# Loads, dense pieces and stores on two DMA queues, in a one-tile loop

**Trace summary.** How to read it: one execution, slowest core, us unless ns; L and a number is a source line. 1 busy time by engine, 2 the same in 40 slices (tenths; PEclk the granted TensorE clock), 3 DMA queues, 4 the chain that set the end, 5 groups by cost and what they waited for, 6 DMA issues and landing times.

```text
span 1211.5 us, 81259 instructions
## 1 busy us (share of the span) xinstructions
PE 825.2 (68%) x36096; PEld 778.2 (64%) x36096; DVE 448.4 (37%) x642; ACT 504.7 (42%) x769; POOL 439.4 (36%) x3206
## 2 busy tenths in 40 slices
PE   4687676766776677766775767667667676776762
PEld 4677666666666666666675757567667666665662
DVE  2344333433433333333333333334343343433331
ACT  2355343433434444443444434434344343443431
POOL 0354333433433334334333333333333433433342
PEclk8899888888989888888888888988898898887986
DMA  9599999979999999999999999999899999999997
GB/s 391 227 396 405 424 414 367 419 296 423 415 358 419 351 420 387 399 416 349 418 386 393 417 361 418 357 403 418 306 423 366 411 424 367 418 354 418 414 365 271
DMA packets 53515, 466.05 MB, mean 385 GB/s; under 512 B 4352, under 2 KB 20736, under 8 KB 20736
## 3 DMA queue, kind: packets, MB, share of 16 engines
q1 hardware_dynamic: 53504, 465.91, 95.6%
HBM read 226.49 MB, written 247.79 MB: 391 GB/s over the span
## 4 chain that ended last, share of the span: by engine, by line
DMA 67%; SPq 21%; PE 6%; issue 3%; POOL 1%; ACT 0%; DVE 0%; POOLq 0%; DVEq 0%
DMA out_dram<-row_buf 65%; SPq L104 16%; SPq L99 5%; PE turned_ps L131 3%; DMA row_buf<-sparse_dram 2%; PE gram_ps L146 2%; SPq L107 1%; POOL row_buf L249 1%; ACT gram L218 0%; DVE gram_rows L181 0%; DVE emb_t L176 0%; SPq L112 0%; ACT emb_t L209 0%; SPq L103 0%; SPq L98 0%
## 5 line engine op out<-in xcount | busy, mean ns | idle before, releaser
L131 PE MATMUL turned_ps<-ident,row_buf 128*128 128x128 f32 x3328 | 516.5, 326 | 333.6 <-DMA row_buf<-sparse_dram 321.5
L249 POOL COPY row_buf<-gram_rows 128x25 f32<-128x25 f32 (+24 forms) x3200 | 438.7, 202 | 755.2 <-DVE gram_rows L181 755.2
L131 PEld LDWEIGHTS turned_ps<-ident,row_buf 128*128 128x128 f32 x3328 | 477.8, 172 | 352.3 <-issue 342.6
L209 ACT COPY emb_t<-turned_ps 128x384 f32<-128x384 f32 x512 | 281.0, 549 | 530.1 <-PE turned_ps L131 529.5
L176 DVE COPY emb_t<-turned_ps 128x512 f32<-128x512 f32 (+1 forms) x512 | 319.2, 643 | 313.7 <-PE turned_ps L131 312.0
L146 PEld LDWEIGHTS gram_ps<-emb_t 128*32 128x32 f32 x32768 | 300.4, 109 | 60.9 <-issue 49.7
L146 PE MATMUL gram_ps<-emb_t 128*32 128x25 f32 x32768 | 314.0, 193 | 32.6 <-issue 15.2
L181 DVE STREAM_TRANSPOSE gram_rows<-gram 128x800 f32<-128x800 f32 x128 | 129.4, 1011 | 430.1 <-ACT gram L218 430.1
L218 ACT COPY gram<-gram_ps 128x400 f32<-128x400 f32 x256 | 222.4, 869 | 148.1 <-PE gram_ps L146 144.2
L209 ACT ACT_TABLE_LOAD x1 | 1.3, 1283 | 9.6 <-PE turned_ps L131 9.6
L192 DVE MEMSET emb_t<- 128x768 f32 x2 | 1.4, 698 | 1.3 <-PEq L262 1.2
## 6 DMA issues: line engine op xcount, KB each, us to landing
out_dram<-row_buf SPq DMA_DIRECT2D x128, 1826.5 KB, 26.1
row_buf<-sparse_dram SPq DMA_DIRECT2D x128, 1664.0 KB, 21.7
out_dram<-dense_dram SPq DMA_DIRECT2D x16, 512.0 KB
```

The costliest lines, as they stand in the source:

```text
L131: last = nc.tensor.transpose(at, row_buf[:, u, f * D:(f + 1) * D], ident[:, :])
L209: nc.scalar.copy(dst, src).then_inc(gathered[c % TBANKS], 1)
L249: last = nc.gpsimd.tensor_copy(row_buf[:, u, at:at + NL - f], gram_rows[u % 2][:, f, f + 1:NF])
```

**Starting point.**

| | before |
|---|---|
| median of the runs | 1211.55 us |
| the profiled execution's own time | 1213.29 us |
| its span in the trace | 1211.5 us |
| bytes moved by DMA | 466.05 MB, mean 385 GB/s |
| share of the 16 DMA engines' time in the queue's packets | 95.6% |
| PE busy | 825.2 us (68%) |
| ACT busy | 504.7 us (42%) |
| DVE busy | 448.4 us (37%) |
| POOL busy | 439.4 us (36%) |
| chain that ended last | DMA 67%, SPq 21%, PE 6% |

**Reference program.**

```
# sparse_features [16384, 3328] f32, dense_features [16384, 128] f32
emb = sparse_features.reshape(16384, 26, 128)
gram = einsum('bfd,bgd->bfg', emb, emb)
interactions = gram[:, IU, JU]                 # triu_indices(26, k=1): 325 pairs
return concatenate([sparse_features, interactions, dense_features], axis=1)  # [16384, 3781]
```

**Modification.** SyncE's queue now carries the loads and, behind each load, a dense copy of that tile alone (128 samples). ScalarE issues the stores on its own queue, each after the gathers of the following tile. `emb_t` and `gram_ps` are single. TensorE's loop computes the products of tile t and then turns tile t+1. ScalarE gathers five of the eight chunks of turned features, VectorE three, and both take up a tile's Gram matrix before the next tile's gathers.

```diff
-    dense_g = dense.rearrange("(g b) n -> g b n", g=groups)
-    out_g = out.rearrange("(g b) n -> g b n", g=groups)
+    dense_t = dense.rearrange("(t p) n -> t p n", p=P)
+    ACT_CHUNKS = (0, 1, 3, 5, 7)
+    DVE_CHUNKS = (2, 4, 6)
...
-        emb_t = [sb(f"emb_t{i}", [P, QUAD, NQUAD, QUAD]) for i in range(2)]
+        emb_t = sb("emb_t", [P, QUAD, NQUAD, QUAD])
-        gram_ps = [ps(f"gram_ps{i}", HALVES) for i in range(2)]
+        gram_ps = ps("gram_ps", HALVES)
...
         @block.sync
-            def group(g, first=False, last=False):
-                for u in range(SLOTS):
-                    sp.wait_ge(packed[u % 2], START + earlier(g, u) + 1)
-                    sp.dma_start(out_t[g * SLOTS + u][:, 0:row_w], row_buf[:, u, :]).then_inc(stored[u], 16)
-                    if not (first and u + AHEAD < SLOTS or last and u + AHEAD >= SLOTS):
-                        load(g, u + AHEAD)
-                sp.dma_start(out_g[g][:, row_w:], dense_g[g]).then_inc(dense_copied, 16)
+            def load(g, u):
+                sp.dma_start(row_buf[:, u, 0:sparse_w], sparse_t[g * SLOTS + u]).then_inc(loaded[u], 16)
+            def copy_dense(t):
+                sp.dma_start(out_t[t][:, row_w:], dense_t[t]).then_inc(dense_copied, 16)
+            for u in range(SLOTS):
+                load(0, u)
+                copy_dense(u)
+            with sp.Fori(1, groups) as g:
+                for u in range(SLOTS):
                     sp.wait_ge(stored[u], 16 * g)
+                    load(g, u)
+                    copy_dense(g * SLOTS + u)
...
         @block.tensor
+            def products(tile):
+                for k in range(TBANKS):
+                    pe.wait_ge(gathered[k], START + (tile + 1) * USES)
                 for h in range(HALVES):
+                    pe.wait_ge(gram_moved, FREE + tile * HALVES + h - 1)
...
+            QUARTET = SLOTS // 2
             pe.wait_ge(ident_ready, 1)
-            turn(0, 0, 0)
+            turn(0, 0)
             with pe.Fori(0, groups) as g:
+                with pe.Fori(0, 2) as b:
+                    with pe.Fori(0, QUARTET) as s:
+                        products(g * SLOTS + b * QUARTET + s)
+                        for hi in range(2):
+                            with pe.If(b == hi):
+                                for lo in range(QUARTET):
+                                    u = hi * QUARTET + lo + 1
+                                    with pe.If(s == lo):
+                                        if u < SLOTS:
+                                            turn(g, u)
+                                        else:
+                                            with pe.If(g < groups - 1):
+                                                turn(g + 1, 0)
...
         @block.vector
             def group(g, last):
                 for u in range(SLOTS):
+                    turn_blocks(g, u)
                     if not (last and u == SLOTS - 1):
                         gather(g, u + 1)
-                    turn_blocks(g, u)
...
         @block.scalar
+            def store(g, u):
+                act.wait_ge(packed[u % 2], START + earlier(g, u) + 1)
+                act.dma_start(out_t[g * SLOTS + u][:, 0:row_w], row_buf[:, u, :]).then_inc(stored[u], 16)
             def group(g, last):
                 for u in range(SLOTS):
+                    move(g, u)
                     if not (last and u == SLOTS - 1):
                         gather(g, u + 1)
-                    move(g, u)
+                    store(g, u)
```

More of the change, by code:

```diff
@@ L12 @@
 SLOTS = 8
-AHEAD = 6
 BANK = 512
@@ L73, in interactions_kernel @@
         gathered = [sem(f"gathered{i}") for i in range(TBANKS)]
-        gram_done = [sem(f"gram_done{i}") for i in range(2)]
-        gram_moved = [sem(f"gram_moved{i}") for i in range(2)]
+        gram_done = sem("gram_done")
+        gram_moved = sem("gram_moved")
         gram_read = [sem(f"gram_read{i}") for i in range(2)]
@@ L80, in interactions_kernel, with chunk_views @@
         START = 1
+        FREE = HALVES
         def earlier(g, u):
             return g * (SLOTS // 2) + u // 2
-        def chunk_views(u, c):
+        def chunk_views(c):
             f0, nf = chunks[c]
-            dst = emb_t[u % 2][:, :, :, f0:f0 + nf].rearrange("d q i f -> d i q f")
+            dst = emb_t[:, :, :, f0:f0 + nf].rearrange("d q i f -> d i q f")
             src = turned_ps[c % TBANKS][:, 0, :].rearrange(
@@ L94, in _, with turn @@
         def _(sp):
-            def load(g, u, first=False):
-                g, u = g + u // SLOTS, u % SLOTS
-                if not first:
-                    sp.wait_ge(stored[u], 16 * g)
-                sp.dma_start(row_buf[:, u, 0:sparse_w], sparse_t[g * SLOTS + u]).then_inc(loaded[u], 16)
-            def group(g, first=False, last=False):
-                for u in range(SLOTS):
-                    sp.wait_ge(packed[u % 2], START + earlier(g, u) + 1)
-                    sp.dma_start(out_t[g * SLOTS + u][:, 0:row_w], row_buf[:, u, :]).then_inc(stored[u], 16)
-                    if not (first and u + AHEAD < SLOTS or last and u + AHEAD >= SLOTS):
-                        load(g, u + AHEAD)
-                sp.dma_start(out_g[g][:, row_w:], dense_g[g]).then_inc(dense_copied, 16)
[L109 to L114, removed]
+            def load(g, u):
[7 more added lines that the diff above has]
+                for u in range(SLOTS):
+                    sp.wait_ge(stored[u], 16 * g)
+                    load(g, u)
+                    copy_dense(g * SLOTS + u)
             for u in range(SLOTS):
                 sp.wait_ge(stored[u], 16 * groups)
-            sp.wait_ge(dense_copied, 16 * groups)
+            sp.wait_ge(dense_copied, 16 * tiles)
         @block.tensor
         def _(pe):
-            def turn(g, u, tile):
+            def turn(g, u):
+                tile = g * SLOTS + u
                 pe.wait_ge(loaded[u], 16 * (g + 1))
@@ L132, in turn @@
                     last.then_inc(turned, 1)
-            def products(b, tile, pair):
-                emb = emb_t[b]
+            def products(tile):
+                for k in range(TBANKS):
+                    pe.wait_ge(gathered[k], START + (tile + 1) * USES)
                 for h in range(HALVES):
[L137 to L141, removed]
+                    pe.wait_ge(gram_moved, FREE + tile * HALVES + h - 1)
                     for j in range(PER_BANK):
@@ L144, in products @@
                         for i in range(NQUAD):
[L145 to L150, removed]
+                            at = gram_ps[i * QUAD:(i + 1) * QUAD, h, j * NL:(j + 1) * NL]
+                            last = nc.tensor.matmul(at, emb_t[:, q, i, :], emb_t[:, q, i, 0:NL], start=True, stop=True)
+                    last.then_inc(gram_done, 1)
+            QUARTET = SLOTS // 2
             pe.wait_ge(ident_ready, 1)
-            turn(0, 0, 0)
+            turn(0, 0)
             with pe.Fori(0, groups) as g:
[L154 to L164, removed]
+                with pe.Fori(0, 2) as b:
[11 more added lines that the diff above has]
+                                                turn(g + 1, 0)
         @block.vector
@@ L169, in gather @@
                 g, u = g + u // SLOTS, u % SLOTS
-                for c in range(0, CHUNKS, 2):
-                    if c == 0:
-                        dve.wait_ge(gram_done[u % 2], START + earlier(g, u) * HALVES)
+                for c in DVE_CHUNKS:
                     dve.wait_ge(turned, (g * SLOTS + u) * CHUNKS + (c + 1))
-                    dst, src = chunk_views(u, c)
+                    dst, src = chunk_views(c)
                     nc.vector.tensor_copy(dst, src).then_inc(gathered[c % TBANKS], 1)
             def turn_blocks(g, u):
-                dve.wait_ge(gram_moved[u % 2], START + 1 + (earlier(g, u) + 1) * HALVES)
+                dve.wait_ge(gram_moved, FREE + (g * SLOTS + u + 1) * HALVES)
                 dve.wait_ge(packed[u % 2], START + earlier(g, u))
@@ L191, in _ @@
                 dve.sem_inc(gram_read[i], START)
-                nc.vector.memset(emb_t[i][:, :, :, NF:], 0.0).then_inc(zeroed, 1)
-            dve.wait_ge(zeroed, 2)
+            nc.vector.memset(emb_t[:, :, :, NF:], 0.0).then_inc(zeroed, 1)
+            dve.wait_ge(zeroed, 1)
             gather(0, 0)
@@ L202, in gather @@
                 g, u = g + u // SLOTS, u % SLOTS
-                for c in range(1, CHUNKS, 2):
-                    if c == 1:
-                        act.wait_ge(gram_done[u % 2], START + earlier(g, u) * HALVES)
+                for c in ACT_CHUNKS:
                     act.wait_ge(turned, (g * SLOTS + u) * CHUNKS + (c + 1))
-                    dst, src = chunk_views(u, c)
+                    dst, src = chunk_views(c)
                     nc.scalar.copy(dst, src).then_inc(gathered[c % TBANKS], 1)
@@ L212, in move @@
                 for h in range(HALVES):
-                    act.wait_ge(gram_done[u % 2], START + earlier(g, u) * HALVES + (h + 1))
```

(15 more changed lines are left out.)

**Estimate beforehand.** The prediction took the kernel to be bound by its transfers: 1211.55 us less 35 us of idle DMA engines and 5 us of overlap between two queues gave about 1171 us, with a range of 1132 to 1199.

**After the run.** New time over old: 1.0123, so slower.

The changed kernel took 1233.33 us, the median of five runs (1221.41 to 1241.67), against 1212.61 us of the kernel before (1209.68 to 1212.97). The ratio is 1.0123, with a 95% interval from 1.0069 to 1.0177: slower by about 1.2%. The ratio is taken over the undisturbed runs, three of the five of the kernel after. The profiled execution took 1233.33 us itself, with a span of 1231.5 us.

What follows compares the result with a forecast made beforehand.

Steps and rivals of the forecast that it cites:

- the compute loop does not bound: TensorE's loop at 6.1 to 7.7 us and ScalarE's at 7.2 us stay below a tile's about 9.1 us of transfers.
- The way to the other side: Store issue on ScalarE, held by its full queue, delays moves and gathers: 9.6 us a tile, 1230 us; slower had chance 0.09.
- 35 us of idle engines: Around each dense copy DMA engines run dry, 2.2 us a group, 35 us in 16 groups; the change removes about that.
- one long issue of 16.22 us: On SyncE, the store behind the 1,024-row dense copy holds the engine 16.22 us, so nothing more is queued and engines idle.
- a gain of 5 us: With two queues, part of the small dense packets' cost may overlap with other transfers; 5 us were taken off.
- The long issues: SyncE's 16.22 us store issue behind each dense copy; pieces of 128 rows should not fill the queue like this.
- the dense packets: Small packets of the dense copies cost about 4.1 us per dip, 66 us in all; left unchanged, nothing counted for them.

**Why the prediction was wrong.**

The prediction was 1171 us, 3% faster; 1233.33 us were measured, and by the ratio the kernel is 1.2% slower.

**What the time is made of.** The main cause of the loss is that loads and stores stand on two queues. In the changed loop with dense pieces, the kernel took 1233.3 us with the stores on ScalarE's queue and 1166.7 us with them on SyncE's; with one dense copy per eight tiles, 1252.5 and 1186.9 us. By the ratios to the kernel before, that is 4.8% (58 us) and 5.4% (65 us). The rest of the change gains: the one-tile loop alone took 1186.9 us against 1210.0 before, 1.8%, and the small pieces, added to it on one queue, another 1.7%. So -1.8 - 1.7 + 4.8 is about the +1.2% measured.

**Right: the compute loop does not bound.** The prediction gave TensorE 6.1 to 7.7 us a tile and ScalarE's chain 7.2 us. With its load there a tile took 7.1 us, below the 9.6 us of the transfers. The way to the other side that it named, ScalarE's store issue held up by a full queue, did not occur: that issue took 0.34 us each time, 43 us in all. The 1230 us that it gave for this way are close to the measured time by luck.

**Wrong: the step from 35 us of idle engines to 35 us of gain.** It took the mean share of 16 engines (0.82 in a dip) for idle time of all, with one long issue of 16.22 us as its cause. But a transfer has landed only when the last of its 16 engines is done. Before, one engine ended each load 5.7 us after the fifteenth on average, and at least one was busy at every moment from 80 to 1150 us; 24.4 us had exactly one. Followed through the packet records, packet after packet, the engine that finishes last pauses 3.9 us in 997. The dips were mostly the other fifteen waiting for it, and their idle time is by itself no reserve. The Trainium skill, page "DMA: Bandwidth & Descriptors", section "Latency and other measured facts", says that two engines of 16 are usually slower in traces, with a guessed cause that concerns transfers issued by GpSimd. Here no transfer is issued by GpSimd, and one of the 16, which the records do not name, was slower all the same: with one queue and pieces its stores took 591 ns in the median, where 546 is the median of all.

**Wrong: the second queue was priced as a gain of 5 us.** The prediction said that with two queues part of the packets may overlap; it had no other term for the split. Nothing overlapped on an engine: it runs one packet at a time, from the two queues in turn, and the packets got longer. On the engine that finishes last a load took 554.6 ns after, and 510.9 ns with the stores back on SyncE's queue; a store 611.7 and 598.2, a dense packet 28.4 and 27.1. That is 8 x (43.7 + 13.5 + 1.3) = 468 ns a tile, or 60 us in 128 tiles, about the 58 us of the loss; three quarters of it are slower loads. The figures go with the split in each kernel that was followed in this way (all but the two-queue one with one dense copy per eight tiles): 555 to 566 ns a load and 611 to 616 a store where loads and stores stood on two queues, 509 to 511 and 593 to 599 where they stood on one, in the same loop.

**The long issues again.** They moved to the dense pieces (5.21 us median) and looked like the cause of the dips to 299 GB/s. With at most three loads queued they fell to 0.59 us, and the time stayed at 1232.8 us. They show that a queue is full, not what fills it.

**Mis-sized: the dense packets.** The prediction gave them 66 us, worked out from the rate in the dips. Their records add up to 33.7 us of the 16 engines' time before and 28.2 after. Cutting them into pieces, with all transfers on one queue in the changed loop, gained 20 us, where the prediction expected 35 from the shorter issue.

**Missed: the loop's own gain of 23 us.** The prediction counted nothing. The start is part of it (up to 80 us, no engine busy for 3.7 instead of 11.1 us). The other part is that on the last engine a load took 511 instead of 526 ns and a store 599 instead of 611. Why, the runs do not show.

**What stays open.** Why packets take longer when loads and stores stand on two queues. It is not the dense packets: without those of tiles 1 to 127, all loads took 594 ns on average and the kernel still took 1202.2 us. It is not a second queue at work: with only the dense pieces on ScalarE's queue it took 1165.1 us. It is not the load that comes directly behind a store on the same engine: on the last engine of the kernel after such loads took 557 ns, and those behind another load 554. Being in step is not enough either. In the kernel after, from 80 to 1150 us, 70% of the loads ran while at least 12 engines were loading; these took 578 ns on average and the others 521, where the one-queue kernel with pieces has 50%, 550 and 535 ns. But with at most three loads queued it was 74%, 564 and 549 ns: as much company, a difference as small as on one queue, and the same 1232.8 us. One rival was not tried: two queues on which loads are held to the order in which one queue issues them, each behind the store of six tiles earlier. So it is not shown whether the queues themselves or the lost order lengthens the packets.

**What to carry to other kernels.**

Where transfers bound a kernel, ask for the DMA engine that finishes last, not for the mean share: if one engine is hardly ever idle, dips of the mean are a consequence, and only fewer or quicker packets on that engine shorten the run. A time to landing that falls for one direction and grows for the other (26.1 and 21.7 us became 11.9 and 46.7) can mean that the engines serve two queues in turn, and says nothing of more being moved. Here, loads and stores kept in one queue in program order were 58 to 65 us faster than the same transfers on two queues, with either size of the dense copies; take the parts of such a change one by one, for two of the three here were gains.

**What the runs showed of the hardware that was not expected.**

- One of 16 engines was slower than the rest in every kernel with loads and stores on one queue: its stores took 578 to 591 ns in the median against 546, its loads 502 against 498. It trailed the 15th engine by 4.7 to 11.2 us on average there, and by up to 41.5 us with two queues.
- An engine with work on two queues takes one packet of each in turn, whatever their size, so packets, not bytes, set the shares. With 18 against 9 packets a tile the loads trailed (46.7 us to landing); with 9 against 9 the stores did (45.2 us).
- Load packets of 13,312 bytes took 498 ns in the median in every kernel, but averaged 542 ns with one queue and pieces, 558 with two, and 594 with two and hardly any dense copy.
